# First expert layer of a four-block network: 128-slot tiles with the tokens stationary, and each expert's weights loaded once

**Trace summary.** The page is one execution under the profiler, slowest core; times in us unless marked ns, Lnnn a source line. Parts: engine busy times, 40 slices in busy tenths (PEclk is TensorE's granted clock), DMA queues, the critical chain, the costliest instruction groups (busy, mean ns, idle before and its releaser), DMA issues. The chain is left out here.

```text
span 1001.2 us, 16842 instructions
## 1 busy us (share of the span) xinstructions
PE 839.4 (84%) x5243; PEld 718.6 (72%) x5259; DVE 646.2 (65%) x1261; ACT 434.8 (43%) x1098; POOL 451.9 (45%) x383
## 2 busy tenths in 40 slices
PE   5915899999996169999999980599759799999996
PEld 3414788888885169999999980377558677777775
DVE  7775566655654449999999976678757633433333
ACT  7333555555561135555555531488724122212210
POOL 0005744433433556656665537555261644444442
PEclk9957999999997569999999995599959799999999
DMA  4004000000004446767767613000011111111101
GB/s 176 0 19 145 1 2 1 0 0 0 0 1 188 174 138 205 218 200 220 210 204 219 204 62 112 1 1 0 1 57 56 37 56 37 55 44 48 55 0 43
DMA packets 40455, 79.84 MB, mean 80 GB/s; under 512 B 5984, under 2 KB 20448, under 8 KB 40416
## 3 DMA queue, kind: packets, MB, share of 16 engines
q1 hardware_dynamic: 33968, 70.57, 22.7%
q10 hardware_dynamic: 4912, 4.59, 1.3%
q0 software_dynamic: 1536, 4.20, 1.2%
HBM read 68.33 MB, written 11.01 MB: 79 GB/s over the span
## 5 line engine op out<-in xcount | busy, mean ns | idle before, releaser
L85 POOL TENSOR_TENSOR c_w_lo<-c_w,c_w_hi 128x512 fp32r<-128x512 f32 x105 | 139.9, 1333 | 97.6 <-ACT c_w_hi L963 96.6
L85 POOL TENSOR_TENSOR e_h_lo<-e_hid,e_h_hi 128x512 fp32r<-128x512 f32 x48 | 64.7, 1348 | 136.2 <-DVE e_h_hi L1986 136.2
L92 PE MATMUL gu_ps<-xT_hi,c_w_hi 128*128 128x256 f32 x420 | 121.3, 289 | 1.4 <-DVE xT_lo L85 1.4
L93 PE MATMUL gu_ps<-xT_lo,c_w_hi 128*128 128x256 f32 x420 | 119.9, 286 | 0.0
L94 PE MATMUL gu_ps<-xT_hi,c_w_lo 128*128 128x256 f32 x420 | 119.9, 286 | 0.0
L85 DVE TENSOR_TENSOR c_w_lo<-c_w,c_w_hi 128x256 fp32r<-128x256 f32 x105 | 100.6, 958 | 3.2 <-ACT c_w_hi L963 3.2
L1979 DVE TENSOR_TENSOR e_gated<-e_ring,e_silu 128x512 f32<-128x512 f32 x40 | 27.7, 692 | 113.7 <-PE e_ring L94 113.7
L963 ACT ACTIVATE c_w_hi<-c_w 128x768 fp32r<-128x768 f32 x105 | 88.0, 840 | 9.1 <-ACT ys L972 9.1
L1763 ACT ACTIVATE e_silu<-e_ring 128x512 f32<-128x512 f32 x40 | 24.0, 599 | 152.0 <-PE e_ring L94 152.0
L92 PEld LDWEIGHTS gu_ps<-xT_hi,c_w_hi 128*128 128x128 f32 x420 | 81.8, 195 | 1.8 <-DVE xT_lo L85 1.8
L93 PEld LDWEIGHTS gu_ps<-xT_lo,c_w_hi 128*128 128x128 f32 x420 | 81.9, 195 | 0.0
(11 more groups left out here) (314 smaller groups left out, 2443.8 us busy)
## 6 DMA issues: line engine op xcount, KB each, us to landing
c_w<-in_pack SPq DMA_DIRECT2D x105, 384.0 KB, 3.4
pack<-in_pack SPq DMA_DIRECT2D x24, 448.0 KB, 3.3
x_slots<-zeros SPq DMA_DIRECT2D x4, 960.0 KB, 7.9
xs<-x_slots SPq DMA_DIRECT2D x15, 256.0 KB, 3.2
y_slots<-ys ACTq DMA_DIRECT2D x15, 256.0 KB, 3.4
w_stage<-in_wo SPq DMA_DIRECT2D x4, 512.0 KB, 3.9
x<-in_x SPq DMA_DIRECT2D x2, 512.0 KB, 5.0
a_stage<-in_wq SPq DMA_DIRECT2D x2, 512.0 KB, 8.6
```

The lines of the kernel that those rows point to most:

```text
L85: return eng.tensor_tensor(out, x, high.bitcast(fp32), ALU.subtract)
L92: pe.matmul(out, sh, mh, start=first, stop=False, skip_group_check=True)
L93: pe.matmul(out, sh, ml, start=False, stop=False, skip_group_check=True)
```

**Timings so far.**

- median of three runs: 1004.22 us
- the profiled execution: its own time, its span: 1003.06 us, 1001.2 us
- TensorE busy in the span: 839.4 us (84%)
- VectorE, ScalarE, GpSimd busy: 646.2, 434.8, 451.9 us
- granted TensorE clock, mean: 0.906 of full speed
- loads of the layer's weights: 105 of 384 KB

**Computes.**

```python
logits = ht @ gate_w                              # ht: 1024 x 256, gate_w: 256 x 8
top_vals, top_idx = jax.lax.top_k(logits, 2)
gates = jax.nn.softmax(top_vals, axis=-1)
for e in range(8):
    we = jnp.sum(gates * (top_idx == e), axis=-1)
    ye = jax.nn.silu(ht @ w1[e]) * (ht @ w3[e]) @ w2[e]   # w1, w3: 256 x 896, w2: 896 x 256
    out = out + we[:, None] * ye
```

**Change tried.** A tile has 128 slots, and there are 23 of them, unrolled. The tile's tokens are the stationary operand and the weights move, 512 columns at a time (256 columns of w1 beside the same 256 of w3; the last group is half as wide). The hidden values then come out with tokens on partitions; TensorE turns them with seven 128x128 transposes, and ScalarE and VectorE split the turned values for the second product. The experts' weights sit in a ring of three whole experts, each loaded once in six pieces and split once: experts 0 and 1 by ScalarE and VectorE, expert 2 by ScalarE and GpSimd, experts 3 to 7 by GpSimd alone. An expert's load waits until the last tile of the expert three before it is done. TensorE reads from a table, for every tile, where in the ring its expert lies and which expert has to be ready. The slot buffer is cleared from a constant in the kernel's first stage, not in this one. Some scratch tiles now share memory with others (not shown).

```diff
+SLOTS = P
+TILES = 2 * T // SLOTS + E0 - 1
-RING = 4
-SLOTS = 256
+UPS = [min(C, FF0 - C * q) for q in range(-(-FF0 // C))]     # 256, 256, 256, 128
+PIECES = [(UP_AT[q], UP_AT[q] + 2 * CB * UPS[q]) for q in range(len(UPS))] + [(DOWN_AT, DOWN_AT + 4 * C), (DOWN_AT + 4 * C, PACK0)]
+HELD = 3
+HALVES = [(0, 4), (4, FB)]
...
 sync:
-                for i in range(4):
-                    sp.dma_start(flat[:, 1920 * i:1920 * (i + 1)], zeros[:, :]).then_inc(slots_clear, 16)
...
+                for e in range(E0):
+                    if e == HELD:
+                        sp.wait_ge(end_set, 1)
                         sp.wait_ge(sent, 16 * 2 * B)
+                        for j in range(2):
+                            load_x(sp, j)
+                    if e >= HELD:
+                        freed = sp.value_load(end[0:1, e - HELD:e - HELD + 1], min_val=1, max_val=TILES)
+                        sp.wait_ge(tile_done, freed)
+                    load_w(sp, e)
...
 tensor:
+                def up(j, q, at):
+                    n = UQ * j + q
+                    if q == 0:
+                        pe.wait_ge(xT_lo_done, j + 1)
+                    wait_past(pe, hid_done, n - UQ + 1)
+                    out = gu_ps[q][:, :, :].rearrange("p r s -> p (r s)")[:, 0:2 * UPS[q]]
+                    for c in range(CB):
+                        cols = bass.ds(at + UP_AT[q] + 2 * UPS[q] * c, 2 * UPS[q])
+                        t = products(pe, out, (xT_hi[j % 2][:, c, :], xT_lo[j % 2][:, c, :]), (w_hi[:, cols], w_lo[:, cols]),
+                                     c == 0, c == CB - 1)
+                    t.then_inc(gu_made, 1)
...
+                def turn_hidden(j, h):
+                    lo, hi = HALVES[h]
+                    pe.wait_ge(hid_done, UQ * j + 2 * (h + 1))
+                    wait_past(pe, hT_lo_done, 2 * j + h - 1)
+                    for f in range(lo, hi):
+                        t = pe.transpose(hT_ps[h][:, f - lo, :], hid[:, P * f:P * (f + 1)], k.ident[:, :])
+                    t.then_inc(hT_made, 1)
+
+                def down(j, h, at):
+                    pe.wait_ge(hT_lo_done, 2 * j + h + 1)
+                    if h == 0:
+                        wait_past(pe, y_out, j)
+                    for f in range(*HALVES[h]):
+                        cols = bass.ds(at + DOWN_AT + C * f, C)
+                        t = products(pe, y_ps, (hT_hi[:, f, :], hT_lo[:, f, :]), (w_hi[:, cols], w_lo[:, cols]), f == 0, f == FB - 1)
+                    if h == 1:
+                        t.then_inc(tile_done, 1)
+
+                turn(0)
+                pe.wait_ge(base_set, 1)
+                before_at = None
+                for j in range(TILES):
+                    at = pe.value_load(base[0:1, j:j + 1], min_val=0, max_val=PACK0 * (HELD - 1))
+                    held_by = pe.value_load(need[0:1, j:j + 1], min_val=1, max_val=E0)
+                    pe.wait_ge(w_ready, held_by)
+                    up(j, 0, at)
+                    if j:
+                        turn_hidden(j - 1, 1)
+                    up(j, 1, at)
+                    if j:
+                        down(j - 1, 0, before_at)
+                    if j + 1 < TILES:
+                        turn(j + 1)
+                    up(j, 2, at)
+                    if j:
+                        down(j - 1, 1, before_at)
+                    turn_hidden(j, 0)
+                    up(j, 3, at)
+                    before_at = at
...
 gpsimd:
+                for e in range(HELD, E0):
+                    for i in range(NP):
+                        pool.wait_ge(w_in[e % HELD][i], 16 * (e // HELD + 1))
+                        round_piece(pool.tensor_copy, e, i).then_inc(hi_done, 1)
+                    for i in range(NP):
+                        pool.wait_ge(hi_done, NP * (e - HELD) + i + 1)
+                        t = rest_piece(pool, e, i)
+                    t.then_inc(w_ready, 1)
```

More of the change, by code:

```diff
@@ L810 @@
 FB = FF0 // P
+SLOTS = P
+TILES = 2 * T // SLOTS + E0 - 1
 PACK = 4 * P + C
-RING = 4
-SLOTS = 256
-SG = SLOTS // P
-TILES = 2 * T // SLOTS + E0 - 1
+UPS = [min(C, FF0 - C * q) for q in range(-(-FF0 // C))]
+UP_AT = [2 * CB * C * q for q in range(len(UPS))]
+DOWN_AT = 2 * CB * FF0
+PACK0 = DOWN_AT + FB * C
+PIECES = [(UP_AT[q], UP_AT[q] + 2 * CB * UPS[q]) for q in range(len(UPS))] + [(DOWN_AT, DOWN_AT + 4 * C), (DOWN_AT + 4 * C, PACK0)]
+HELD = 3
+HALVES = [(0, 4), (4, FB)]
 MAGIC = 1.5 * 2.0 ** 23
@@ L844, in experts0_stage @@
         ended, expert_f = m.sb("ended", [P, TILES, E0]), m.sb("expert_f", [P, TILES])
[L845 to L858, removed]
+        held = m.sb("held", [P, 3, TILES])
+        need, base, end = m.sb("need", [P, TILES], u32), m.sb("base", [P, TILES], u32), m.sb("end", [P, E0], u32)
@@ new lines, in experts0_stage @@
+        w_hi, w_lo = m.sb("c_w_hi", [P, HELD * PACK0], f32r), m.sb("c_w_lo", [P, HELD * PACK0], f32r)
+        h2T = w_hi[:, PACK0 * (HELD - 1):PACK0 * (HELD - 1) + B * C].bitcast(fp32).rearrange("p (b c) -> p b c", b=B)
+        xs = [m.sb(f"xs{i}", [P, C]) for i in range(2)]
+        xT_hi = [m.sb(f"xT_hi{i}", [P, CB, P], f32r) for i in range(2)]
+        xT_lo = [m.sb(f"xT_lo{i}", [P, CB, P], f32r) for i in range(2)]
+        silu = [m.sb(f"silu{i}", [P, C]) for i in range(2)]
+        hid = m.sb("hid", [P, FF0])
@@ L859, in experts0_stage @@
+        hT_hi, hT_lo = m.sb("hidT_hi", [P, FB, P], f32r), m.sb("hidT_lo", [P, FB, P], f32r)
+        ys = [m.sb(f"ys{i}", [P, C]) for i in range(2)]
+        w1 = k.z[:, 0:2 * CB, :].rearrange("p (i o) c -> p i o c", i=2)
         w_step = k.w_step
         w_top, w_inv = m.sb("w_top", [P, 2 * CB]), m.sb("w_inv", [P, 2 * CB])
-        w_q = m.sb("w_q", [P, 2, CB, C], bf16)
-        w_diag = m.sb("w_diag", [P, CB, P])
+        w_q = k.z[:, 2 * CB:3 * CB, :].rearrange("p o c -> p (o c)").bitcast(bf16).rearrange("p (i o c) -> p i o c", i=2, o=CB)
@@ L863, in experts0_stage @@
+        w_diag = k.z[:, 3 * CB, :].rearrange("p (o q) -> p o q", o=CB)
         ones32, identb = m.sb("ones32", [P, P]), m.sb("c_identb", [P, P], bf16)
[L864 to L867, removed]
+        xT_ps = m.ps("xT_ps", [P, 2 * CB, P])
+        gu_ps = [m.ps(f"gu_ps{q}", [P, 2, C]) for q in range(len(UPS))]
@@ L869, in experts0_stage @@
+        hT_ps = [m.ps(f"hidT_ps{i}", [P, 4, P]) for i in range(len(HALVES))]
+        yc_ps = m.ps("yc_ps", [P, 2, C])
+        y_ps = yc_ps[:, 0, :]
+        cnt_ps = yc_ps[:, 1, 0:3 * B * E0].rearrange("p (i b e) -> p i b e", i=3, b=B)
         s = lambda name: m.sem("c_" + name)
-        consts_in, zeros_set, slots_clear = s("consts_in"), s("zeros_set"), s("slots_clear")
+        consts_in, thresholds_set = s("consts_in"), s("thresholds_set")
         rms_step, h2_done, h2T_made, h2T_out = s("rms"), s("h2"), s("h2T_made"), s("h2T_out")
@@ L874, in experts0_stage @@
         pick_done, picked_done, ranks_made, plan_step = s("pick"), s("picked"), s("ranks_made"), s("plan_step")
-        slot_done, expert_done, sent = s("slot"), s("expert"), s("sent")
-        w_in = [s(f"w_in{f}") for f in range(FB)]
-        w_hi_done, w13_lo_done, w2_lo_done = s("w_hi"), s("w13_lo"), s("w2_lo")
+        slot_done, sent = s("slot"), s("sent")
+        w_in = [[s(f"w_in{n}_{i}") for i in range(len(PIECES))] for n in range(HELD)]
+        hi0_done, hi_done, w_ready, tile_done = s("hi0"), s("hi"), s("w_ready"), s("tile_done")
         xs_in = [s(f"xs_in{i}") for i in range(2)]
         xT_made, xT_hi_done, xT_lo_done = s("xT_made"), s("xT_hi"), s("xT_lo")
-        gu_made, silu_done, hid_done, h_hi_done, h_lo_done = s("gu_made"), s("silu"), s("hid"), s("h_hi"), s("h_lo")
-        added, y_out = s("added"), s("y_out")
+        gu_made, silu_done, hid_done = s("gu_made"), s("silu"), s("hid")
+        hT_made, hT_hi_done, hT_lo_done, y_out = s("hT_made"), s("hT_hi"), s("hT_lo"), s("y_out")
         stored = [s(f"stored{i}") for i in range(2)]
+        end_set, base_set = s("end_set"), s("base_set")
         base_done = s("base")
@@ L885, in experts0_stage, with piece, round_piece, rest_piece @@
             s("w1_in"), s("w_step"), s("w_q"), s("w_diag"), s("w_turned"), s("w_copied"), s("row_made"), s("row_out"), s("ones_set"))
[L887 to L906, removed]
-        with nc.Block() as block:
+        UQ = len(UPS)
+        NP = len(PIECES)
+        def piece(tile, e, i):
+            at = PACK0 * (e % HELD)
+            return tile[:, at + PIECES[i][0]:at + PIECES[i][1]]
+        def round_piece(eng_copy, e, i):
+            return eng_copy(piece(w_hi, e, i), piece(w_lo, e, i).bitcast(fp32))
+        def rest_piece(eng, e, i):
+            return eng.tensor_tensor(piece(w_lo, e, i), piece(w_lo, e, i).bitcast(fp32), piece(w_hi, e, i).bitcast(fp32), ALU.subtract)
+        with nc.Block() as block:
+            def load_w(eng, e):
+                for i, (lo, hi) in enumerate(PIECES):
```

(190 more changed lines are left out.)

62 lines of the change are left out of this document (21 added, 41 removed).

**Forecast.** TensorE was taken to bound the tile loop: 194 us for 23 tiles, about 0.5 us a tile for dependences and about 7 us for the start gave 213 against 236 us. Predicted run: 980 us, range 957 to 1004 us.

**Outcome.** The edit saved 3.5% of the run time.

| | before | after |
|---|---|---|
| median of four runs | 1004.02 us | 968.44 us (965.35 to 969.01) |
| ratio | | 0.9653, 95% interval 0.9596 to 0.9709 |
| span of the profiled execution | 1001.2 us | 967.1 us |
| stage's first DMA issue to the loop's first matmul | 51.4 us | 53.8 us |
| tile loop, first matmul to the end of the last | 236.1 us | 197.7 us |

The kernel became 3.5% faster. Of the 34.1 us between the two spans the tile loop gives 38.4 us. The way from the stage's start to the loop takes back 2.4 us, and the parts ahead of this stage and after it another 1.9 us (0.6 + 1.8 - 0.5).

A forecast was written before the change was run, and what follows sets the result against it.

The forecast's parts named there:

- The bound and the direction: Tile loop: TensorE is the bound and never pauses; the loop falls from 236 us to 213 us, a gain of 23 us.
- counts of matmuls: Tile loop: 1890 matmuls before (15 tiles x 126); after, 18 of 512 columns, 27 of 256 and 9 transposes a tile.
- The tile's sum: TensorE's work in one new tile: 4.14 + 3.21 + about 1.1 = 8.45 us, and 194 us for 23 tiles.
- 0.5 us a tile: Tile loop: about 0.5 us a tile added for two table reads, turning the hidden values and small switches between matmul kinds.
- The second term: Start of the new tile loop: about 7 us added.
- a misreading of the old loop: Old tile loop: 225 us of its 236.1 us to matmuls, 11 us to the slow clock at its start and stalls.
- routing and scatters: Ahead of the tile loop: these stay, and clearing the slots was not on that path.
- 22 us of GpSimd: Weight preparation: about 13.5 us of rests and 8.4 us of rounding an expert, against about 25 us of TensorE work.
- The rival: Tile loop: table reads and silu-to-second-product chain idle TensorE some 2.5 us a tile, run about 1027 us; slower by over 2%: 0.09.

**Why the prediction was right, and where it was too small.**

**The bound and the direction were right.** The prediction said that TensorE bounds the tile loop and that the change matters only by TensorE's work in it. Both traces show TensorE at the full clock and without a pause in all of the loop but its two ends; at the start the granted clock is 0.50 (0.72 from 364 to 368 us before the change, 0.56 in the same stretch after it). The loop went from 236.1 to 197.7 us, and that is more than the whole change in the time (1004.02 to 968.44 us).

**The main cause is the number of slots.** A slot is a row of the padded buffer, and the loop works every slot, full or empty. With tiles of 128 the experts need 23 x 128 = 2944 slots for any distribution; with tiles of 256 they needed 15 x 256 = 3840. With 30 tiles of 128, which is 3840 slots again, the new kernel took 1026.06 us, 22 us more than the kernel before, and its loop 257.5 us. In numbers of the loop: seven tiles of 8.42 us fewer are 59 us; 30 half tiles at 8.42 instead of 7.78 us would cost 19 us more; the two ends of the loop cost about 1 us more; the sum is 38 to 39 us, and 38.4 were measured. The prediction computed this through counts of matmuls and did not say that it is the slots that gain and the form (tokens stationary, weights moving) that costs.

**The new form is what lets the small tile pay.** The old form (weights stationary, tokens moving) with tiles of 128 slots took 1284.94 us in its one execution: a matmul with 128 moving columns costs there what one with 256 costs at the same clock (0.213 us), and the clock stayed at half. Letting the weights move keeps the moving side at 256 or 512 columns whatever the tile. The price is nine transposes a tile where the old form had two per 128 slots. The width of 512 instead of 256 is only 3.3 us of the loop, shown by cutting each wide matmul in two: the tile took 8.55 us instead of 8.42 us. That the weights are split once per expert was not tested apart from the form.

**The tile's sum was right, its terms a little less.** It added 4.14 us for 18 matmuls of 512 columns, 3.21 us for 27 of 256 and about 1.1 us for nine transposes, 8.45 us a tile; 8.42 us were measured. By the starts in the trace the transposes take 0.79 us and the matmuls 7.63 us, because the first matmul behind a change of kind holds the next one back for up to 0.09 us more than the others do. That the two errors of 0.3 us cancel is luck.

**Two terms of the sum were mis-sized, and with them the gain.** The prediction added 0.5 us a tile, 11.5 us in all, for the table reads, the turning of the hidden values and small switches. The measured period leaves nothing for them beyond the tile's sum: the switches are the 0.3 us just named, and for the table and the hidden values TensorE does not wait in a steady tile. The second term, 7 us for the slow clock at the start, measured 4.0 us with the drain at the end included (197.7 - 23 x 8.42). Behind it stands a misreading of the old loop, which gave 11 us to its slow start and to stalls: 15 tiles of 15.55 us are 233.3 of the 236.1 us, so that the two ends of the loop took only 2.9 us. The other 8 us lay in the tiles, most of them for each tile's four transposes of tokens, which the count of 126 matmuls left out. The two terms together make the loop 197.7 us instead of the predicted 213 us, and the gain 36 us instead of 24 us.

**What stands ahead of the loop did not quite stay.** The prediction took routing and scatters as unchanged. The scatters are prepared on GpSimd, and in the new kernel VectorE takes the rests of the first two experts (weight minus its rounded part) at the same time. The preparation of one rose from about 0.96 us to as much as 1.97 us, and the last scatter started 23.3 instead of 19.4 us after the first; since the rest of the way was shorter, the way to the loop became only 2.4 us longer. With those rests held back until the scatters had landed, each took 0.96 to 1.23 us again, with the same loads in flight, and the last started after 19.3 us. The Trainium skill, "SBUF — State Buffer", section "SBUF: two separate sides", says that VectorE and GpSimd share one pair of ports as an exclusive lock, and that an operation of VectorE with two inputs in SBUF takes it against a GpSimd operation that reads SBUF. These runs agree: the rest is such an operation, and in the changed kernel's trace a scatter was lengthened by at most 1.0 us, less than the 1.2 us of one rest of 1024 columns.

**The weights kept up, with more room than predicted.** The prediction had 22 us of GpSimd for an expert's rounding and rests. They measured 17.9 us, since a rounding copy of 1024 columns takes about 1.04 us where the small copies of the old trace suggested 1.6 us. The last expert was ready 65 us before the loop's end.

**The rival did not come.** It was that the new dependences leave TensorE idle 2.5 us in every tile. From the loop's first matmul to its last TensorE waited 1.2 us, in the last tile, and 0.2 us once before.

**What to carry to other kernels.**

Where a kernel works every slot of a padded layout, count slots before instructions: a finer tile can gain although each slot costs more, and running the new form with the old number of slots separates the two in one run. The operand that is cut finer should here be the stationary one, so that the moving side stays wide. Take a period of the steady loop from the trace, with everything that the engine starts in it, transposes too, and add stalls only where a chain is longer than the work that stands between its ends.

**What the runs showed of the hardware that was not expected.**

At the lower clock (granted 0.50, which is 1.2 GHz) a matmul with 128 moving columns of these rounded operands starts about 0.21 us after the one before it in the stream. One with 256 columns does the same, as the start of the old kernel's loop shows in TensorE's timeline:

```profile
361.03 0.41 PE L93 MATMUL gu_ps<-xT_lo,c_w_hi 128*128 128x256 f32 x1
361.25 0.41 PE L94 MATMUL gu_ps<-xT_hi,c_w_lo 128*128 128x256 f32 x1
361.46 0.41 PE L92 MATMUL gu_ps<-xT_hi,c_w_hi 128*128 128x256 f32 x1
```

The Trainium skill, "TensorE: Matmul & The Clock Gate", section "Back-to-back issue gap", gives the isolated gap at this clock as the number of columns over 1.2 GHz, and says as well that in a stream of weight loads and matmuls both set the spacing. By the formula 128 columns would take 0.107 us, an estimate; this stream, with a weight load before every matmul, takes twice that, and the measurement decides.

The old kernel's trace points to the weight load. The router's matmuls stand in the same timeline, not rounded and with 8 moving columns only:

```profile
319.68 6.83 PE L1013 MATMUL cnt_ps<-gate_w,h2T 128*128 128x8 f32 x32
```

They too start 0.213 us apart (6.83 / 32) at the granted clock 0.50, each behind the load of a 128x128 block of 4-byte values. For the rounded operands no run changed the weight load alone.

In the one execution of the old form with small tiles the granted clock stayed at 0.50 through the 525 us of the loop, although the trace has TensorE busy in all of it. In the old kernel with 256 columns it rose early in the loop (busy time by engine, the clock third from the end):

```profile
364.00:368.00 4.00, 4.00 (x28) 4.00 (x27) 3.71 (x8) 2.15 (x6) 1.94 (x2) 0.72 0.35 98
368.00:372.00 4.00, 4.00 (x36) 4.00 (x35) 3.97 (x8) 1.95 (x4) 2.52 (x3) 1.00 0.42 110
```

A full busy row is thus no sign of a full clock. Why the 128-column stream did not raise it stays open.

GpSimd and VectorE block each other, and the one that waits counts as busy. First the rests by VectorE and by GpSimd in the run in which VectorE's were held back until the scatters had landed, then VectorE's in the loop of the kernel before (shortest, median and longest in ns, first and last start):

```profile
L910 DVE TENSOR_TENSOR c_w_lo<-c_w_lo,c_w_hi x12: 679/1212/10085, 358.7 to 378.8; 128x1024 fp32r<-128x1024 f32 x8, 128x512 fp32r<-128x512 f32 x2, 128x768 fp32r<-128x768 f32 x2
L910 POOL TENSOR_TENSOR c_w_lo<-c_w_lo,c_w_hi x6: 1255/2332/2350, 357.3 to 379.9; 128x1024 fp32r<-128x1024 f32 x4, 128x512 fp32r<-128x512 f32 x1, 128x768 fp32r<-128x768 f32 x1
...
L85 DVE TENSOR_TENSOR c_w_lo<-c_w,c_w_hi x86: 414/1184/1331, 400.4 to 589.1; 128x256 fp32r<-128x256 f32 x86
```

VectorE's twelve rests took 21.0 us instead of 12.1 us, but all of the difference is in the first, which took 10.09 us and ended 1.1 us after the last of five rests that GpSimd took meanwhile, in its usual time. The other way round, in the trace of a version that cuts the wide matmuls in two with the halves interleaved, one scatter's preparation took 12.11 us, as long as VectorE's twelve rests together. In the old loop VectorE's rest of 256 columns took between 0.41 and 1.33 us beside GpSimd's rests; so part of VectorE's 47 busy us of 50 was, it seems, waiting. In the new loop, where each of VectorE's operations has one input in PSUM (TensorE's output memory), it is busy 18.3 of 50 us beside GpSimd's work and 18.9 us without it.
